# Nine expert tiles get their own plan and begin right after the last out product of attention

## The chip, the cores and the metric

The program runs on one core of one Trainium2 chip. The metric is the device time of one execution in microseconds (us); the time of a kernel is the median of its runs. TensorE multiplies matrices, VectorE, ScalarE and GpSimd do the rest of the arithmetic, SyncE issues most of the transfers. Each engine works through its own list of instructions in order and waits on semaphores for the others.

## The reference

All data is float32. B = 8 batches of S = 256 rows of width D = 256, H = 16 heads of 64, E = 4 experts of hidden width F = 1024.

```
x = x + attention(layernorm(x), ctx)     # layernorm, q/k/v, softmax, w_out, + b_out, * tanh(gate)
xn = layernorm(x)
e = argmax(xn @ Wr + br)                 # one expert for each row
x = x + relu(xn @ We1[e] + be1[e]) @ We2[e] + be2[e]
```

Only the expert that a row has chosen is needed, so a kernel may sort the rows by expert and multiply each row with one expert's weights.

## The kernel before

**Precision.** Every product that feeds the output is done in three: each operand is split into a rounded high part and a rest, and high x high, high x low and low x high are summed (`three`, L1106). The high parts are copies on ScalarE, the rests subtractions on VectorE. A 128x512 piece of a weight is a chunk; the first and the second expert matrix have 16 chunks each (`ffn_hi` L672, `w1_low` and `w2_low` L965 to L971).

**Attention.** A loop runs over 8 batches of 4 quads (`quads`, L322); a quad is four heads. In a quad n TensorE projects q and k for quad n+1, transposes the normalised probabilities of quad n, computes the scores of quad n+1 and then the products with v (`attend`, L1167). Around it ScalarE takes the exponentials (L587) and copies transposed probabilities and high parts out of PSUM, VectorE takes the row maxima (L795), inverse sums and rests, and GpSimd multiplies the probabilities with the inverse sums (`normalise`, L485). The out projection of batch b, the layer norm, the router, the rank of each row among the rows of its expert and the scatter of the rows into a table in DRAM (`send`, L448) are spread over the quads of batches b+1 and b+2. Each expert has a region of that table; `run` holds the next free row of each. The order of all this is written out by hand in each engine's list.

**Between attention and experts.** For the last batch these steps have no later quads to hide in. After the last out product (L1292) come, one after another: residual (L981) and layer norm (L985), xf transposes, router, choice and rank (L1295 to L1299), the places of the rows (L996), the scatter of the last batch (L521), the plan, which turns the counts of the experts into a list of 19 tiles of 128 rows with the expert and the first row of each (L1000 to L1024), the gather of the first two tiles (L403 to L407), and their row norm and transposes (L1072, L1349). SyncE pads the end of each region with empty rows (L386 to L390), so that a last tile that isn't full reads rows that the output ignores. The chunks of w1 and w2 are split into their parts around these steps (L652 and L677 to L685 on ScalarE; L973 to L993, L1027 and L1074 to L1082 on VectorE). The weights w2 and three of the four rows of the first bias are loaded from ScalarE's queue in quad 30 (L663 to L669), the last row and the second bias by SyncE after `phase_a_left` (L393 to L395), as their places in SBUF are still used by attention.

**Expert tiles.** Tile n is step n of each engine (`expert_tiles`, L328). TensorE's step (L1355) is: first half of up of tile n+1 (6 products of 128x512), 8 transposes of the hidden layer of tile n, 2 transposes of the rows of tile n+2, second half of up, and down of tile n (24 products of 128x256). The first down waits for all 16 rests of w2 (L1335). VectorE's step (L1084) is the row norm of tile n+2, bias adds, the rests of the hidden layer and the output sum; GpSimd adds the second bias and scatters the finished rows to the output (L528 to L551); SyncE gathers the rows of tile n+2 (L408 to L411).

Of the kernel before, what the change touches and what calls it, by code (L numbers as in the profile page):

```python
# [17 lines left out]
P = 128  # L18
# [13 lines left out]
NG = NT + E - 1  # L32
RW = D + 3
# [5 lines left out]
def attention_and_routed_ffn(nc, x, ctx, gamma, beta, w_q, w_kv, w_out, b_out, gate,  # L39
# [3 lines left out]
    with es:  # L43
# [29 lines left out]
        w_hi = a_sb("w_hi", [P, CO * CH], F32R)  # L73
        w_lo = a_sb("w_lo", [P, CO * CH], F32R)
# [3 lines left out]
        ct_lo = a_sb("ct_lo", [P, 2 * DC * S], F32R)  # L78
        wo_hi = a_sb("wo_hi", [P, (WCH - CO) * CH], F32R)
        wo_lo = a_sb("wo_lo", [P, (WCH - CO) * CH], F32R)  # L80
        qk_hi_sb = a_sb("qk_hi_sb", [P, QS * 2 * S], F32R)
        qk_lo_sb = a_sb("qk_lo_sb", [P, QS * 2 * S], F32R)
        v_sb = a_sb("v_sb", [P, 2 * TB * CH])
        c_in = a_sb("c_in", [P, TB * D])
        p_sb = a_sb("p_sb", [P, 4 * TB * S])
        pt_sb = a_sb("pt_sb", [P, 4 * TB * S])
        o_hi = a_sb("o_hi", [P, (HP + 2) * S], F32R)
        o_lo = a_sb("o_lo", [P, (HP + 2) * S], F32R)
        xn = a_sb("xn", [P, TB * D])
        xt_f = a_sb("xt_f", [P, DC * S])  # L90
        xf = a_sb("xf", [P, TB * D])
        stage = a_sb("stage", [P, 2 * TB * RW])
        bo_b = a_sb("bo_b", [P, D])
        neg_max = a_sb("neg_max", [P, 4 * TB])
        row_sum = a_sb("row_sum", [P, 4 * TB])
        inv_sum = a_sb("inv_sum", [P, 4 * TB])
        bst = a_sb("bst", [P, TB * 6])
        mv = a_sb("mv", [P, TB * 2])
        rstd = a_sb("rstd", [P, TB])
        var_e = a_sb("var_e", [P, TB])  # L100
        bst3 = a_sb("bst3", [P, TB * 6])
        mv3 = a_sb("mv3", [P, TB * 2])
        var_e3 = a_sb("var_e3", [P, TB])
        rstd3 = a_sb("rstd3", [P, TB])
        empty = xn[:, 0:RW]
        lgb = a_sb("lgb", [P, TB * E])
        best = a_sb("best", [P, TB])
        eq = a_sb("eq", [P, TB * E])
        score = a_sb("score", [P, TB * E])
        top = a_sb("top", [P, TB])  # L110
        hot = a_sb("hot", [P, TB * E])
        rkc = a_sb("rkc", [P, 2 * TB * E])
        off1 = a_sb("off1", [P, E])
        pos4 = a_sb("pos4", [P, TB * E])
        pos4h = a_sb("pos4h", [P, TB * E])
        pos_f = a_sb("pos_f", [P, TB])
        pos_i = a_sb("pos_i", [P, 2 * TB], I32)
        e_w = a_sb("e_w", [P, E])
        upper = a_sb("upper", [P, P])
        ones_pp = a_sb("ones_pp", [P, P])  # L120
# [3 lines left out]

        def f_sb(name, shape, dt=F32):
            return keep(name, shape, dt)


        w1_hi = f_sb("w1_hi", [P, E * DC * F], F32R)
        w2_lo = f_sb("w2_lo", [P, E * FC * D], F32R)  # L130
        w2_raw = w2_lo[:, :].bitcast(F32)
        w2_hi = f_sb("w2_hi", [P, E * FC * D], F32R)
        b1_b = x_all
        assert NT * D == E * F
        b2_b = f_sb("b2_b", [P, E * D])
        ones_e = f_sb("ones_e", [P, E])
        n_f = f_sb("n_f", [P, E])
        n_i = f_sb("n_i", [P, E], I32)
        t_i = f_sb("t_i", [P, E], I32)
        t_f = f_sb("t_f", [P, E])  # L140
        t_inc = f_sb("t_inc", [P, E])
        skip = f_sb("skip", [P, E])
        reg0 = f_sb("reg0", [P, E])
        g_io = f_sb("g_io", [P, NG])
        g_ge = f_sb("g_ge", [P, (E - 1) * NG])
        g_sk = f_sb("g_sk", [P, E * NG])
        g_ex = f_sb("g_ex", [P, NG])
        g_row = f_sb("g_row", [P, NG])
        g_i = f_sb("g_i", [P, NG], I32)
        g_r = f_sb("g_r", [P, NG], I32)  # L150
        xg = f_sb("xg", [P, 2 * RW])
        xfg = f_sb("xfg", [P, 2 * D])
        xgt_hi = f_sb("xgt_hi", [P, 2 * DC * P], F32R)
        xgt_lo = f_sb("xgt_lo", [P, 2 * DC * P], F32R)
        h1 = f_sb("h1", [P, 2 * F])
        h1t_hi = f_sb("h1t_hi", [P, 2 * F], F32R)
        h1t_lo = f_sb("h1t_lo", [P, 2 * F], F32R)
        xb2 = f_sb("xb2", [P, 2 * D])
        idx = f_sb("idx", [P, 2], I32)
        y_sb = f_sb("y_sb", [P, 2 * D])  # L160
# [11 lines left out]
        xt_ps = banks[6:8]  # L172

# [5 lines left out]
        w1_in, w2_in = sem("w1_in"), sem("w2_in")  # L179
# [24 lines left out]
        phase_a_left, empty_row_made = sem("phase_a_left"), sem("empty_row_made")  # L204

        xf_done, hot_done, pos_done = sem("xf_done"), sem("hot_done"), sem("pos_done")
        plan_done, idx_done, xfg_done = sem("plan_done"), sem("idx_done"), sem("xfg_done")
# [42 lines left out]
        def bank_of(jb):  # L250
            return m_ps[jb % 2]

        def wq_ap(w, dc, hp):
            c = (CQ + 2 * dc) * CH + hp * P
            return w[:, c:c + P]

        def wk_ap(w, dc, hp):
            c = (CK + 2 * dc) * CH + hp * P
            return w[:, c:c + P]

        def wv_ap(w, dc, half):
            c = (CV + 2 * dc + half) * CH
            return w[:, c:c + CH]
# [17 lines left out]
        def chunk(w, wo, piece):  # L281

            c, a, z = piece
            return w[:, c * CH + a:c * CH + z] if c < CO else wo[:, (c - CO) * CH + a:(c - CO) * CH + z]
# [1110 lines left out]
```

## Time and profile before

| | |
|---|---|
| median of 3 runs (lowest, highest) | 564.46 us (564.24, 565.05) |
| the profiled execution | 566.87 us |
| its span, first to last instruction | 565.2 us |
| mean granted TensorE clock | 0.970 of full speed |
| busy: TensorE, VectorE, ScalarE, GpSimd | 92%, 64%, 54%, 38% |

The profiled execution took 2.41 us longer than the median; 1.7 us of it lie outside the span. Line numbers in the rows are those of the kernel's code. A row of a timeline gives the start, how long the instructions take together, the engine, the line, what is written and read, and in brackets how long the engine was idle before and what ended that. Two instructions that follow each other overlap by their tails, so that a group's time divided by its count is a better price than the time of one. `bank` is a bank of PSUM, `w_lo` and `w_hi` are chunks of weights, `xg` and `xfg` gathered rows before and after their norm, `PEclk` the granted clock of TensorE in tenths.

### The profile page before, as it was taken

The page shows a single profiled execution, that of the slowest core. Times are in us where ns is not written, and L with a number is a line of the kernel's source. Part 1 is how long each engine was busy: PE and PEld are TensorE (multiplying, and loading weights), DVE is VectorE, ACT ScalarE, POOL GpSimd, SP SyncE. Part 2 cuts the span into 40 slices and gives each one's busy share as a digit, 9 for nine tenths or more (in the row PEclk, how much of TensorE's full clock was granted, in tenths as well). Part 3 has the DMA queues.
Part 4 walks back from the last instruction along what each step waited for, and adds up shares of the span by engine and source line. Part 5 has one row for each costly group of instructions (what it writes and reads, how often), then busy time and mean ns, then how long its engine had stood idle before and what let it go on. Part 6 is the DMA issues. An engine that isn't in the chain of part 4 may idle for free.

```text
span 565.2 us, 11689 instructions
## 1 busy us (share of the span) xinstructions
PE 522.0 (92%) x4202; PEld 455.8 (81%) x4202; DVE 363.4 (64%) x879; ACT 304.8 (54%) x865; POOL 212.2 (38%) x260
## 2 busy tenths in 40 slices
PE   2899999999999999999999999999617999999995
PEld 2678898888888789888888988987516999999994
DVE  3887657656756874776676587466799455555552
ACT  4777666676656766666675666767541111111220
POOL 1254443254352445344445334544220222222331
PEclk9999999999999999999999999998857999999998
DMA  8600061000000000000000000007940011111100
GB/s 271 221 22 1 1 248 69 1 21 0 2 20 21 1 20 20 1 16 25 2 1 20 1 2 21 29 1 249 298 135 11 30 39 39 34 46 39 39 20 16
DMA packets 20566, 29.00 MB, mean 51 GB/s; under 512 B 2335, under 2 KB 17056, under 8 KB 20384
## 3 DMA queue, kind: packets, MB, share of 16 engines
q1 hardware_dynamic: 13488, 14.09, 8.4%
q10 hardware_dynamic: 5344, 9.96, 4.9%
q0 software_dynamic: 1680, 4.22, 2.1%
q8 instruction: 35, 0.57, 0.4%
q14 instruction: 19, 0.16, 0.1%
HBM read 22.06 MB, written 6.60 MB: 51 GB/s over the span
## 4 chain that ended last, share of the span: by engine, by line
PE 88%; DVE 5%; ACT 2%; DMA 2%; issue 1%; POOL 1%; SPq 0%; POOLq 0%; DVEq 0%; ACTq 0%
PE bank L1110 18%; PE bank L1111 17%; PE bank L1112 17%; PE bank L1176 10%; PE bank L1163 10%; PE bank L1149 9%; PE bank L1330 3%; PE bank L1137 2%; PE bank L1199 1%; ACT p_sb L590 1%; DVE w_lo L962 1%; DMA w_lo<-in_w_kv 1%; PE bank L1310 1%; DVE w_lo L745 1%; DMA expert_rows<-stage,pos_i 0%
## 5 line engine op out<-in xcount | busy, mean ns | idle before, releaser
L489 POOL TENSOR_TENSOR p_sb<-p_sb,inv_sum 128x512 f32<-128x512 f32 x128 | 131.7, 1043 | 166.8 <-DVE inv_sum L803 166.8
L590 ACT ACTIVATE p_sb<-bank,neg_max 128x256 f32<-128x256 f32 x256 | 118.9, 478 | 33.4 <-DVE neg_max L797 33.4
L598 ACT ACTIVATE pt_sb<-bank 128x512 f32<-128x512 f32 x128 | 70.2, 605 | 63.1 <-PE bank L1163 62.9
L797 DVE TENSOR_REDUCE neg_max<-bank 128x2 f32<-128x512 f32 x128 | 81.3, 679 | 11.2 <-PE bank L1149 11.2
L792 DVE TENSOR_TENSOR qk_lo_sb<-bank,qk_hi_sb 128x512 fp32r<-128x512 f32 x64 | 44.1, 689 | 57.5 <-ACT qk_hi_sb L585 57.5
L699 ACT ACTIVATE h1t_hi<-bank 128x512 fp32r<-128x512 f32 x38 | 20.7, 596 | 104.9 <-PE bank L1330 104.9
L1163 PE MATMUL bank<-ident,p_sb 128*128 128x128 f32 x512 | 68.0, 276 | 3.3 <-POOL p_sb L489 1.5
L1163 PEld LDWEIGHTS bank<-ident,p_sb 128*128 128x128 f32 x512 | 58.9, 143 | 6.8 <-POOL p_sb L489 4.0
L1176 PE MATMUL bank<-pt_sb,v_sb 128*64 128x256 f32 x512 | 62.3, 385 | 0.0
L590 ACT ACTIVATION_READ_ACCUMULATOR p_sb<-bank,neg_max 128x1 f32 x256 | 53.9, 210 | 0.0
L548 POOL DMA_INDIRECT out_x<-y_sb,idx x19 | 19.1, 1004 | 88.8 <-DVE y_sb L1069 88.8
L585 ACT ACTIVATE qk_hi_sb<-bank 128x512 fp32r<-128x512 f32 x64 | 38.6, 604 | 24.1 <-PE bank L1112 21.7
L1176 PEld LDWEIGHTS bank<-pt_sb,v_sb 128*64 128x64 f32 x512 | 33.9, 136 | 18.0
L1110 PE MATMUL bank<-w_hi,h1t_hi 128*128 x152 | 43.1, 284 | 1.1 <-DVE h1t_lo L1053 1.1
L1111 PE MATMUL bank<-w_lo,h1t_hi 128*128 x152 | 43.0, 283 | 0.0
L1112 PE MATMUL bank<-w_hi,h1t_lo 128*128 x152 | 42.9, 282 | 0.0
L1110 PE MATMUL bank<-xt_hi,w_hi 128*128 128x256 f32 x128 | 42.2, 330 | 0.1
L1149 PE MATMUL bank<-qk_hi_sb 64*128 64x256 f32 x256 | 39.6, 305 | 1.3 <-DVE qk_lo_sb L792 1.3
L1110 PE MATMUL bank<-wo_hi,o_hi 128*128 128x256 f32 x128 | 37.3, 291 | 0.0
L1111 PE MATMUL bank<-wo_lo,o_hi 128*128 128x256 f32 x128 | 36.6, 286 | 0.0
L1112 PE MATMUL bank<-wo_hi,o_lo 128*128 128x256 f32 x128 | 36.5, 285 | 0.0
L1111 PE MATMUL bank<-xt_lo,w_hi 128*128 128x256 f32 x128 | 36.3, 283 | 0.0
(145 smaller groups left out, 1351.5 us busy)
## 6 DMA issues: line engine op xcount, KB each, us to landing
w_lo<-in_we ACTq DMA_DIRECT2D x4, 1024.0 KB, 9.3
w_lo<-in_we ACTq DMA_DIRECT2D x1, 4096.0 KB, 22.8
xg<-expert_rows SPq DMA_DIRECT2D x19, 129.5 KB, 2.1
c_in<-in_ctx SPq DMA_DIRECT2D x8, 256.0 KB, 2.7
expert_rows<-xn SPq DMA_DIRECT2D x5, 388.5 KB, 10.0
x_all<-in_x SPq DMA_DIRECT2D x1, 1792.0 KB, 10.5
w_lo<-in_w_kv SPq DMA_DIRECT2D x3, 512.0 KB, 6.9
x_all<-in_be ACTq DMA_DIRECT2D x1, 1536.0 KB, 7.8
```

The source lines that it names most:

```text
L489: g.tensor_tensor(pv, pv, rs, ALU.mult).then_inc(norm_done, 1)
L585: a.activation(qk_pair(qk_hi_sb, 2 * (n % 2) + k), bank_of(jb)[:, :], ACT.Copy).then_inc(qk_hi, 1)
L590: last = a.activation(p_sb[:, (h * TB + t) * S:(h * TB + t + 1) * S], s_ps[h][:, t * S:(t + 1) * S], ACT.Exp, bias=neg_max[:, h * TB + t:h ...
L598: a.activation(pt_sb[:, h * TB * S:(h + 1) * TB * S], t_ps[h % 2][:, :], ACT.Copy).then_inc(pt_done, 1)
L792: v.tensor_tensor(qk_pair(qk_lo_sb, slot), bank_of(qk_job(n, k))[:, :], qk_pair(qk_hi_sb, slot).bitcast(F32), ALU.subtract).then_inc(m_fre ...
L797: v.tensor_reduce(neg_max[:, h * TB:(h + 1) * TB], s_ps[h][:, :].rearrange("p (t k) -> p t k", t=TB), AX.X, ALU.max, negate=True).then_inc ...
L1110: mm(outp, lh, rh, start=first and k == 0, stop=False)
L1111: mm(outp, lh, rl, start=False, stop=False)
L1112: last = mm(outp, ll, rh, start=False, stop=final and k == n - 1)
L1149: last = mm(s_ps[2 * k + j][:, t * S:(t + 1) * S], q_of(qw, slot, j, t), k_of(kw, slot, j), start=(i == 0), stop=(i == 2))
L1163: last = nc.tensor.transpose(t_ps[h % 2][:, kt * S + t * P:kt * S + (t + 1) * P], p_sb[:, c:c + P], ident[:, :])
L1176: last = mm(o_ps[half(j), k * S:(k + 1) * S], v_sb[:, c:c + DH], pt_sb[:, ((2 * k + j) * TB + kt) * S:((2 * k + j) * TB + kt + 1) * S], st ...
```

## The change

The six batches 0 to 5 have 1536 rows. However these fall on the four experts, at least nine tiles are full: `GE = (1536 - 4 * 127 + 127) // 128 = 9`. The change plans these nine tiles from the counts after batch 5, in batch 7 (`first_plan_a`, `first_plan_b`), and the other ten from the final counts (`second_plan_a`), inside step 4 of the tiles; `taken_tiles` works out what the first plan has used of each expert. The rows of tiles 0 and 1 are gathered and normed in batch 7. TensorE does their transposes ahead of the last out products and goes from the last out product straight to up of tile 0. The layer norm, transposes, router, rank, places and scatter of batch 7 move into steps 1 to 4. For this:

- the splitting of w1 into parts moves into batch 7, over ScalarE, VectorE and, for six chunks, GpSimd; w2's high parts come after the last quad on ScalarE, its rests on VectorE after the last residual and in step 0;
- the layout of SBUF changes, so that the first halves of the q and k weights and the v weights lie where w1's high part goes;
- SyncE loads w2 (one transfer for each expert) and the biases, in an order of its own, and pads the regions after that, ahead of the gather of tile 2;
- the out, transposed, router and rank results of batch 7 go to PSUM banks of their own.

```diff
+BE = B - 2
+GE = (BE * S - E * (P - 1) + P - 1) // P
+GL = NG - GE
...
+            sp.wait_ge(m_free, job(B - 2, "out1") + 1)
+            sp.dma_start(b1_b[:, 0:(E - 1) * F],
+                         be1[0:E - 1].rearrange("e n -> (e n)").partition_broadcast(P)).then_inc(b1_in, 16)
+            load_rows(0, 0)
+            load_rows(1, 1)
+            sp.wait_ge(pv_done, NQ - 2)
+            sp.dma_start(b2_b[:, :], be2.rearrange("e n -> (e n)").partition_broadcast(P)).then_inc(b2_in, 16)
+            sp.wait_ge(m_done, job(B - 1, "v1b") + 1)
+            for e in range(E):
+                sp.dma_start(w2_raw[:, e * FC * D:(e + 1) * FC * D].rearrange("p (c n) -> p c n", n=D),
+                             we2[e].rearrange("(c p) n -> p c n", p=P)).then_inc(w2_in[e], 16)
+            sp.wait_ge(xb_done, B)
+            sp.wait_ge(m_free, job(B - 1, "out1") + 1)
+            sp.dma_start(b1_b[:, (E - 1) * F:], be1[E - 1].partition_broadcast(P)).then_inc(b1_in, 16)
+
             sp.wait_ge(run_done, 1)
             for e in range(E):
                 row = sp.value_load(run_i[0:1, e:e + 1], min_val=0, max_val=ROWS - PAD)
                 pad(bass.ds(row, PAD), PAD)
...
+                if last and gq in W1_POOL:
+                    pool.wait_ge(s_done, 4 * n + 1)
+                    for i in W1_POOL[gq]:
+                        ffn_lo(i)
                 for h in range(4):
                     normalise(n, h)
...
+            W1_ONCE = {0: (), 1: (3,), 2: (8,), 3: (12, 13)}
+            W1_MORE = {0: (0,), 1: (4, 5), 2: (9, 10), 3: ()}
+            W1_LAST = {0: (1, 2), 1: (6, 7), 2: (11,), 3: (14, 15)}
...
+            def taken_tiles():
+
+                link(v.tensor_scalar(skip[:, :], t_inc[:, :], float(GE), None, ALU.min))
+                v.memset(taken[:, E:E + 1], 0.0)
+                v.tensor_copy(taken[:, 0:1], skip[:, 0:1])
+                link(v.tensor_tensor(taken[:, 1:E], skip[:, 1:E], skip[:, 0:E - 1], ALU.subtract))
+                link(v.tensor_tensor(skip_c[:, :], taken[:, 1:E + 1], taken[:, 0:E], ALU.subtract))
+                link(v.tensor_scalar(skip_c[:, :], skip_c[:, :], float(P), float(REG), ALU.mult, ALU.add))
+                link(v.tensor_scalar(t_inc[:, 0:1], taken[:, 0:1], float(P), None, ALU.mult))
+                link(v.tensor_scalar(g_base[:, :], g_base[:, :], t_inc[:, 0:1], None, ALU.add))
...
+            W1_EARLY = {0: (), 1: (), 2: (6, 7), 3: (10,)}
...
+                if last:
+                    w1_low(*W1_EARLY[gq])
                 inverse_sums(n, 2)
...
+                    if last:
+                        taken_tiles()
+                        tile_norm(0, 0, 0)
+                        tile_norm(1, 1, 0)
+                        w1_low(9)
+                if gq == 3 and last:
+                    w1_low(11)
...
             for t in range(TB):
                 residual(B - 1, t, job(B, f"out{t}"))
             ex = expert_of(0)
+            w2_low(0, 2)
+            dve.wait_ge(b1_in, 32)
             h_bias(0, 0, ex, 0)
+            w2_low(2, 3)
             h_bias(0, 0, ex, 1)
+            w2_low(3, 5)
...
             def step(n, par, n_half, last):
                 two_ahead = n + 2 < NG
                 if two_ahead:
                     tile_norm(n + 2, par, n_half + 1)
+                early(n)
                 if not last:
...
                     h_bias(n + 1, 1 - par, nxt, 0)
+                if n == 0:
+                    w2_low(5, 7)
                 ht_low(n, par, 0)
                 ht_low(n, par, 1)
+                if n == 0:
+                    w2_low(7, 10)
                 if two_ahead:
                     xg_low(n + 2, par)
                 if not last:
                     h_bias(n + 1, 1 - par, nxt, 1)
+                late(n)
                 y_add(n, par, n_half)
```

`early` holds the moments of batch 7 in step 1, its logits and choice in step 3 and `second_plan_a` in step 4; `late` holds the last six rests of w2 in step 0, its norm in step 1, the copy of its transposes in step 2, its ranks and places in step 3 and the second list in step 4. On TensorE the router stands at the head of step 3, the transposes of batch 7 and the rank after the row transposes of steps 2 and 3.

## Rows read from the trace of the kernel before

**Rows 1.** The page: busy tenths and granted clock, 40 slices of 14.1 us.

```profile
PE   2899999999999999999999999999617999999995
PEclk9999999999999999999999999998857999999998
```

**Rows 2.** Chain that ended last, in order: start us, us, what, xcount.

```profile
401.62 0.49 DVE stage L786
423.77 0.79 PE bank L1110
...
442.10 0.87 PE bank L1330 x8
448.82 0.87 PE bank L1330 x8
```

**Rows 3.** TensorE's timeline, 401 to 438 us; brackets: idle before, and releaser.

```profile
405.20 1.11 PE L1137 MATMUL bank<-ident,xf 128*128 128x128 f32 x4 [3.62 <-DVE xf L734]
421.37 1.09 PE L1310 MATMUL bank<-ident,xfg 128*128 128x128 f32 x4 [10.00 <-DVE xfg L1062]
434.54 0.44 PE L1310 MATMUL bank<-ident,xfg 128*128 128x128 f32 x2 [3.31 <-DVE xfg L1062]
437.42 0.41 PE L1112 MATMUL bank<-w_hi,h1t_lo 128*128 x1
437.63 0.41 PE L1110 MATMUL bank<-w_hi,h1t_hi 128*128 x1
```

**Rows 4.** Windows: length, busy (x) of each engine, granted clock, DMA share, GB/s.

```profile
402.00:418.00 16.00, 3.98 (x16) 3.43 (x16) 12.77 (x56) 9.34 (x18) 5.14 (x9) 0.58 0.82 208
418.00:430.00 12.00, 7.31 (x22) 5.59 (x23) 10.76 (x19) 0.77 (x2) 2.27 (x4) 0.56 0.16 46
```

**Rows 5.** TensorE's timeline in batches 6 and 7: xf transposes and router.

```profile
382.57 0.63 PE L1137 MATMUL bank<-ident,xf 128*128 128x128 f32 x4
347.42 1.05 PE L1199 MATMUL bank<-wr_c,xt_f 128*128 128x4 f32 x8
```

**Rows 6.** Timelines of ScalarE, TensorE and VectorE in quads 29 to 31.

```profile
371.90 1.08 ACT L598 ACTIVATE pt_sb<-bank 128x512 f32<-128x512 f32 x2
373.79 1.95 PE L1176 MATMUL bank<-pt_sb,v_sb 128*64 128x256 f32 x16
378.25 0.69 DVE L792 TENSOR_TENSOR qk_lo_sb<-bank,qk_hi_sb 128x512 fp32r<-128x512 f32 x1 [0.32 <-ACT qk_hi_sb L585]
379.39 0.36 PE L1110 MATMUL bank<-xt_hi,w_hi 128*128 128x256 f32 x1
385.01 1.89 DVE L797 TENSOR_REDUCE neg_max<-bank 128x2 f32<-128x512 f32 x3 [0.80 <-PE bank L1149]
```

**Rows 7.** VectorE: timeline rows, and the line of the row norm (min/median/max ns).

```profile
412.64 0.16 DVE L1000 TENSOR_TENSOR n_f<-run,reg 128x4 f32<-128x4 f32 x1
413.72 0.16 DVE L1006 TENSOR_TENSOR_SCAN t_inc<-ones_e,t_f 128x4 f32<-128x4 f32 x1
429.86 4.30 DVE L962 TENSOR_TENSOR w_lo<-w_lo,w_hi 128x512 fp32r<-128x512 f32 x7
435.00 1.28 DVE L1053 SCALAR_TENSOR_TENSOR h1t_lo<-bank,h1t_hi 128x512 fp32r<-128x512 f32 x2
L1062 DVE TENSOR_SCALAR xfg<-xg x19: 403/406/933, 420.3 to 541.9; 128x256 f32<-128x256 f32 x19
```

**Rows 8.** GpSimd's normalisation and VectorE's places in batch 7; the latter's line.

```profile
344.13 1.04 POOL L489 TENSOR_TENSOR p_sb<-p_sb,inv_sum 128x512 f32<-128x512 f32 x1 [0.58 <-DVE inv_sum L803]
344.55 0.64 DVE L863 TENSOR_TENSOR pos<-rkc,run 128x4 f32<-128x4 f32 x1
L863 DVE TENSOR_TENSOR pos<-rkc,run x8: 150/634/635, 153.1 to 411.6; 128x4 f32<-128x4 f32 x8
```

**Rows 9.** DMA: the pads' line, and the page's gathers (KB each, us to landing).

```profile
DMA to landing us min/median/max: 4.5/10.0/10.7
xg<-expert_rows SPq DMA_DIRECT2D x19, 129.5 KB, 2.1
```

More of the change, by code:

```diff
@@ L928, in body @@
                     ffn_norm_b(b - 1)
-                if gq == (1 if last else 3) and b >= 2:
+                if gq == (0 if last else 3) and b >= 2:
                     dve.wait_ge(m_free, job(b, "rk0") + 1)
                     places(b - 2)
+                if gq == 1 and last:
+                    first_plan_b()
                 if n + 1 < NQ:
@@ L935, in body @@
                     split_lo(OUT[gq])
+                if gq == 0 and last:
+                    first_plan_a()
                 if gq == 0 and not last:
@@ L942, in body @@
                     ffn_norm_a(b - 1, job(b, "out1"))
+                if gq == 1 and last:
+                    w1_low(5)
                 if gq == 2:
@@ L955, in body @@
                         choose(job(b, "lg"))
-            quads(body)
-            def ffn_lo(lo, hi, c, hi_done, done):
-                dve.wait_ge(hi_done, c + 1)
-                v.tensor_tensor(ffn_chunk(lo, c), ffn_chunk(lo, c).bitcast(F32), ffn_chunk(hi, c).bitcast(F32),
-                                ALU.subtract).then_inc(done, 1)
-            def w1_low(a, z):
-                for c in range(a, z):
-                    ffn_lo(w1_lo, w1_hi, c, f1_hi_done, f1_lo_done)
-            def w2_low(a, z):
-                for c in range(a, z):
-                    ffn_lo(w2_lo, w2_hi, c, f2_hi_done, f2_lo_done)
@@ L973, in _ @@
-            w1_low(0, 2)
-            dve.wait_ge(rk6_done, 1)
-            link(v.tensor_copy(rkc[:, :], s_ps[0][:, 0:2 * TB * E]))
-            places(B - 2)
-            v.tensor_copy(run_i[:, :], run[:, :]).then_inc(run_done, 1)
-            w1_low(2, 3)
-            out_low(NQ - 1)
-            w1_low(3, 6)
-            for t in range(TB):
-                residual(B - 1, t, job(B, f"out{t}"))
-            v.memset(b2_b[:, 0:1], 0.0).then_inc(phase_a_left, 1)
-            ffn_norm_a(B - 1, job(B, "out1"))
@@ L1287, in _ @@
             quads(body)
-            project_out_pairs(job(B, "out0"), 0, 1, HP - 4, HP - 2)
-            project_out_pairs(job(B, "out1"), 1, 1, 0, HP - 2)
-            pe.wait_ge(ol_done, NQ)
-            for t in range(TB):
-                project_out_pairs(job(B, f"out{t}"), t, 1, HP - 2, HP).then_inc(m_done, 1)
-            pe.wait_ge(xf_done, B)
-            transposes(job(B, "tf"), xf[:, :])
-            router(B)
-            pe.wait_ge(m_free, job(B, "rk") - 1)
-            rank(B - 1, bank_of(job(B, "rk"))).then_inc(m_done, 1)
-            def expert_of(n):
-                return pe.value_load(g_i[0:1, n:n + 1],
-                                     min_val=0, max_val=E - 1)
             def x_in_tile(n, par):
```

517 lines of the change are left out of this document (306 added, 211 removed).

## The prediction, made before the change was run

> **What bounds the kernel now.** I read the slices of the page first [rows 1]. TensorE is at nine tenths nearly everywhere; the exception is slices 31 and 32 (about 410 to 438 us), and the granted clock falls with it. So one stretch is not TensorE-bound, between the last out product of attention and the expert tiles. The chain of waits [rows 2] says what fills it: from 401.62 us it runs over VectorE (residual), GpSimd, a scatter and a gather of rows, and the copies of w2, until it is back on TensorE at 442.10, the transposes of tile 1's hidden layer. From there the same piece returns every 448.82 − 442.10 = 6.72 us: TensorE is full and nothing else counts. TensorE's own timeline [rows 3] shows what it lacks: 3.62 us for the last xf, 10.00 us for the first rows, 3.31 us before the row transposes of tile 2, while VectorE runs seven copies of w2 in a row, 429.86 to 434.16 [rows 7]. The window from 402 to 418 [rows 4] holds 3.98 us of matmul in 16, at a clock of 0.58. I use two fixed points: the start of the residual that follows the last product (401.62) and the transposes of tile 1 (442.10). The change can act on what lies between, and on batch 7 ahead of it.
>
> **What it would be without any new wait.** After the last product TensorE has, for tile 0, up (12 products), one whole step, and the first half of up of tile 1. A step of 6.72 is 0.87 for the hidden transposes [rows 2], 0.22 for two row transposes (half of the 0.44 at half clock in rows 3), 24 products of down at 0.118 (16 products of that width run 1.95 with their tail, rows 6) or 2.83, and two halves of up, which leaves 1.40 for each. So tile 1's transposes could begin at 401.5 + 0.44 (four row transposes, moved ahead of the last products) + 2.80 + 6.72 + 1.40 = 412.9, 29.2 us early. The last router now sits inside the tiles, on a full TensorE: transposes 0.63, router 1.05 for eight small products [rows 5], rank four such, 0.5; less the tails that overlap (some 0.15 each) about 1.75. That leaves 27.4 us. Four things eat into it.
>
> **One: batch 7 gets longer.** Sixteen copies each of w1_hi and w1_lo, two plans and two row norms now run inside it.
> - ScalarE: two copies stand ahead of the evacuations of the last two transposed heads of quad 29. Those evacuations took 371.90 to 372.98, and attend began at 373.79 [rows 6]: cover 0.8 us. Two copies take 1.08 (two 128x512 activations, same row), so attend is 0.3 late.
> - VectorE, quad 30: two w1_lo copies stand ahead of qk_low of quad 31. One copy costs 4.30 / 7 = 0.61 [rows 7]. qk_low ended at 378.94, and the projection that needs its bank began at 379.39 [rows 6]: cover 0.45. With the wait on GpSimd below it is 0.75 to 1.55 late, the 0.3 included; I take 1.1.
> - VectorE, end of quad 30: ahead of the maxima of quad 31 come taken_tiles (eight small ones; six that wait for the one before at 0.2 each, from 412.64 to 413.72 for six such [rows 7], the rest 0.15: 1.35), two row norms (0.41 by their row, 0.75 for both) and a copy (0.61): 2.7. VectorE was idle 0.80 before those maxima at 385.01 [rows 6], so 1.9 are added. Nothing covers them: TensorE has only the old router there, and idled already.
> - The last quad: two more copies before the last two inverse sums and before the logits; 0.3.
> - GpSimd and VectorE hold each other up. A 4-column add of two SBUF operands takes 0.150 us when alone and 0.635 when it meets the normalisation [rows 8]: it began at 344.55 and ended at 345.19, the normalisation at 345.17. I add 0.5 for the second row norm meeting GpSimd's copy of w1; bounds 0 and 1.04, one such piece.
> - The first plan's two halves and the places of batch 5 sit where VectorE waits for ScalarE; GpSimd's six copies (three, two, one; a 128x512 operation is 1.04, rows 8) run while ScalarE makes the exponentials. Zero; up to 1.04 if the scan meets a copy of GpSimd [rows 8].
> With the row transposes (0.44) the sum is 1.1 + 1.9 + 0.3 + 0.5 + 0.44 = 4.2 us. The last product ends at about 405.7 (403.5 to 407.5).
>
> **Two: w2_lo still stands in front of the first down product.** That product waits for all sixteen w2_lo copies, and every one is still on VectorE after the residuals. Residuals 0.6; 16 x 0.61 = 9.7; four bias adds and two ht_low at 0.61 (1.28 for two is the row) = 3.7; one row norm and one xg_low 0.7 [rows 7]; two loads of an expert number and one meeting with GpSimd, an estimate, 1.0. Sum 15.7, so f2_lo is complete at 405.7 + 15.7 = 421.4. TensorE has done all it can (up 0, up 1, transposes) about 7.3 us after its last product, at 413.0, and waits 8.4 us. w2_hi is ready by then: w2 no longer loads beside the first bias load, and ScalarE has little else. The stall of 10 us is replaced by one of 8, two tiles further on.
>
> **Three: the clock.** After such stalls rows 1 show it at half, and products of down come at 0.21 instead of 0.118 [rows 3]. Before, up of tile 0 began at 423.77 [rows 2]; the window from 418 to 430 has a mean clock of 0.56 [rows 4], which is half speed but for the last 1.4 us, so the half clock lasted until about 428.5, 4.5 to 4.8 us of work. So down of tile 0 costs 4.9 instead of 2.8.
>
> **Four: DMA order on SyncE.** The gather of tile 2 now stands behind the pads of the four regions. A pad took 10.0 us to land in the crowd and 4.5 alone; a gather takes 2.1 [rows 9]. Pads should issue between 401 and 405, the gather lands by 408 to 411, and VectorE asks at 405.7 + 5 = 410.7. I cost it at nothing; the other end is 4 us, as the row norm of tile 2 is ahead of ten w2_lo copies. The second plan, send and gather of tile 9 have five steps of 6.72 of room, and its small operations sit in VectorE's idle third of each step; zero, up to 1 us per step for steps 1 to 4.
>
> **Sum.** Tile 1's transposes: 421.4 + 4.9 + 1.4 = 427.7, against 442.10: 14.4 early. Minus 1.75 for the moved router: 12.6 us. On the profiled execution, 566.87 (span 565.2 and 1.7 around it), that is 554.3. That execution lies 2.4 above the median of 564.46, so the forecast by the median is **551.9**.
>
> **Rivals.**
> A, the forecast: 548 to 555.5.
> B, w2_lo does not hold TensorE up, as the description suggests. Then tile 1's transposes come at 405.7 + 2.8 + 6.72 + 1.4 = 416.6, and the time is 564.46 − 25.5 + 1.75 = 541; 537 if batch 7 is not longer either. Against it: VectorE's queue is in order, and its 9.7 us of copies have only two more adds' worth of gaps. 0.11.
> C, VectorE and GpSimd block each other through batch 7. Six w1_lo copies of VectorE fall among normalisations; if each waits a whole one (1.04 us [rows 8]), 6.2 us, of which 0.9 is counted: 557. The late gather gives 556. For it: row 8 itself. Against it: a copy fits between two normalisations where these wait for inverse sums. 0.23.
> The Trainium skill, "SBUF — State Buffer", section "SBUF: two separate sides", states the rule behind it: the port pair of VectorE and GpSimd is an exclusive lock held for a whole instruction when VectorE has two SBUF inputs, and the loser fully blocks. By that rule, the trace agrees: 0.635 against 0.150.
> D, slower. The row norms of tiles 0 and 1 now stand on VectorE ahead of the maxima of quad 31. Should the first gather land late, its lateness goes one for one into the end of attention. VectorE gets there at about 386; the gain is used up when the rows land at 386 + 12.6 = 398.6, and at 402 the time is 568. For it: SyncE sits in order behind the 1.5 MB bias load. Against it: the plan is ready by 371, and the gather's row says 2.1 us. 0.05.
> E, the first plan comes so late that TensorE waits as before: 564.5, within 0.2%. 30 us of room speak against it. 0.03.
>
> **Numbers.** A 0.58, B 0.11, C 0.23, D 0.05, E 0.03. About 0.2% (1.1 us) is what the measurement can tell from nothing. A, B and C are faster: 0.92; E same: 0.03; D slower: 0.05. The range leaves out most of B, the far end of C, and D and E: 546.5 to 557.5.
>
> **What would show it.** Right: TensorE idle for about 8 us once, before the first down product, released by the last w2_lo copy; no wait on rows or xf; last out product near 405 to 406; maxima of quad 31 near 388 to 389 instead of 385.01; half clock after the stall; steps of 6.72 from tile 1, three of them 0.3 to 1.05 longer. Wrong: a first down product right behind up; a wait on xg anywhere; VectorE's w1_lo copies of 1 us and more, which would be C.

## The result, and the profile after

The changed kernel takes 561.27 us (median of five runs, 560.06 to 561.92) against 564.76 for the kernel before on the same chip; the ratio is 0.9924, with a 95% interval of 0.9907 to 0.9941. It is faster, by 3.5 us. The forecast was 551.9 with a range of 546.5 to 557.5: the sign held, the gain is little more than a quarter of the 12.6 us forecast, and the time lies above the range. The profiled execution took 560.77 us, with a span of 558.8 and a mean clock of 0.985.

The page after, busy tenths and granted clock in 40 slices (14.0 us each):

```profile
PE   3899999999999999999999999988785989999995
PEclk9999999999999999999999999999797999999998
```

Against [rows 1] the hole is shallower and has moved: its worst slice holds 5 tenths where one held 1. But slices 27 and 28 (363 to 391 us), inside batch 7, stand at 8, where the kernel before had nines. TensorE's timeline after (start, duration, what; in brackets the idle time before, and who ended it; PE is TensorE, DVE VectorE, POOL GpSimd, ACT ScalarE):

```profile
395.82 2.97 PE L1287 MATMUL bank<-ident,p_sb 128*128 128x128 f32 x12 [3.11 <-DVE o_lo L876]
...
425.29 0.55 PE L1234 MATMUL bank<-w_hi,h1t_hi 128*128 x1 [7.76 <-DVE w_lo L1039]
431.35 1.03 PE L1444 MATMUL bank<-ident,h 128*128 128x128 f32 x8
...
457.69 0.36 PE L1234 MATMUL bank<-w_hi,h1t_hi 128*128 x1 [1.51 <-DVE h1t_lo L1142]
462.03 1.03 PE L1444 MATMUL bank<-ident,h 128*128 128x128 f32 x8
```

The second and third line have the form that was forecast: one wait of 7.76 us ahead of the first down product, ended by a w2_lo copy, and tile 1's hidden transposes behind it, which in [rows 3] came after waits of 3.62, 10.00 and 3.31 us. The first line is new: 3.11 us in the last quad, where before TensorE waited 0.54 for the same o_lo. So is the fourth, in tile step 4. VectorE's timeline after shows where the first comes from:

```profile
361.74 4.11 DVE L927 CAST t_f<-t_i 128x4 f32<-128x4 int32 x1
...
366.15 1.89 DVE L863 TENSOR_REDUCE neg_max<-bank 128x2 f32<-128x512 f32 x3
...
376.36 1.88 DVE L863 TENSOR_REDUCE neg_max<-bank 128x2 f32<-128x512 f32 x3
...
380.14 2.65 DVE L1031 TENSOR_TENSOR w_lo<-w_lo,w_hi 128x512 fp32r<-128x512 f32 x2
...
389.32 1.21 DVE L967 TENSOR_SCALAR g_base<-g_base,t_inc 128x10 f32<-128x10 f32 x1
...
391.81 1.88 DVE L863 TENSOR_REDUCE neg_max<-bank 128x2 f32<-128x512 f32 x3
...
409.61 0.48 DVE L852 SCALAR_TENSOR_TENSOR stage<-bank,tanh_c,stage 128x256 f32<-128x256 f32 x1 [0.23 <-PE bank L1236]
```

A cast of four columns, in the first half of the first plan, takes 4.11 us; in tile step 4 the same line takes 0.17. Two copies of w1 take 2.65 (two beside nothing take 1.28), and an operation on ten columns 1.21. GpSimd's timeline at the same moments:

```profile
362.06 3.76 POOL L550 TENSOR_TENSOR w_lo<-w_lo,w_hi 128x512 fp32r<-128x512 f32 x3
...
379.76 2.48 POOL L541 TENSOR_TENSOR p_sb<-p_sb,inv_sum 128x512 f32<-128x512 f32 x2
...
389.21 1.28 POOL L550 TENSOR_TENSOR w_lo<-w_lo,w_hi 128x512 fp32r<-128x512 f32 x1 [4.23 <-PE bank L1273]
```

The cast ends at 365.85, when GpSimd's third copy does (365.82), and the ten columns at 390.53 with GpSimd's copy (390.49). The two w1 copies fared otherwise. The first ran from 380.14 to 381.35 and waited only until the first normalisation ended (380.79); it went ahead of the second normalisation, which then took 1.48 instead of 1.03 and held the second copy until 382.24. The maxima, which read a matmul bank, are not held: they run at 0.63 each in all three quads, although quad 30's stand beside GpSimd's w1 copies (from 377.28).

From the first residual of quad 28 (357.20 after, 357.50 before) to four later points on VectorE, in us, this is what batch 7 cost. The clock is the mean granted clock of the 14 us up to the last out product; 1.00 stands for 2.4 GHz, half of it for 1.2. The kernels below the first two are the experiments of the next section. The marks and the clock are those of one profiled execution each, the time is the median; the two lie up to 2.1 us apart (e6 was profiled at 555.79).

| kernel | maxima quad 29 | quad 30 | quad 31 | second residual, last batch | clock | time |
|---|---|---|---|---|---|---|
| before | 4.48 | 16.20 | 27.51 | 44.12 | 0.88 | 564.76 |
| changed | 8.95 | 19.16 | 34.61 | 52.41 | 0.77 | 561.27 |
| e9_gap | 6.49 | 17.04 | 32.49 | 50.82 | 0.76 | 559.70 |
| e2_plan_early | 4.48 | 16.78 | 32.22 | 49.64 | 0.79 | 558.14 |
| e4_norms_late | 8.96 | 19.64 | 32.43 | 49.86 | 0.88 | 557.49 |
| e1_no_pool_copies | 5.13 | 16.78 | 30.03 | 46.59 | 0.88 | 557.48 |
| e7_no_v_copies | 8.96 | 18.59 | 32.37 | 48.6 | 0.88 | 556.48 |
| e6_all | 4.48 | 16.77 | 29.58 | 47.5 | 1.00 | 553.65 |
| e10_all_two | 4.49 | 16.78 | 28.30 | 45.6 | 1.00 | 551.42 |

The prediction had +0.3 at quad 30's maxima, +3.5 at quad 31's, +4.2 at the last out product. Measured: +2.96, +7.10, +8.29.

### The profile page after: what moved, and what is told of

Read it like the earlier page. It is cut to its first block, busy times and chain, and to the rows that moved or that the text cites. A ratio compares the mean times of both kernels' runs of the same rounds, so it can differ in the third digit from the quotient of the medians.

```text
span 558.8 us, 11714 instructions
## 1 busy us (share of the span) xinstructions
PE 521.3 (93%) x4202; PEld 454.7 (81%) x4202; DVE 369.3 (66%) x887; ACT 304.1 (54%) x865; POOL 220.2 (39%) x266
## 4 chain that ended last, share of the span: by engine, by line
PE 83%; DVE 9%; ACT 3%; issue 1%; DMA 1%; POOL 1%; DVEq 0%; POOLq 0%; SPq 0%
PE bank L1234 18%; PE bank L1235 16%; PE bank L1236 16%; PE bank L1300 9%; PE bank L1287 9%; PE bank L1273 8%; PE bank L1444 3%; PE bank L1261 2%; ACT p_sb L647 2%; DVE w_lo L1039 2%; PE bank L1323 1%; DMA w_lo<-in_w_kv 1%; DVE w_lo L1031 1%; DVE t_f L927 1%; POOL p_sb L541 1%
## 5 line engine op out<-in xcount | busy, mean ns | idle before, releaser
L1287 PE MATMUL bank<-ident,p_sb 128*128 128x128 f32 x512 | 69.4, 279 | 7.9 <-DVE o_lo L876 5.3
L1234 PEld LDWEIGHTS bank<-w_hi,h1t_hi 128*128 128x128 f32 x152 | 29.9, 197 | 12.4 <-issue 11.7
L1273 PE MATMUL bank<-qk_lo_sb,qk_hi_sb 64*128 64x256 f32 x256 | 36.1, 278 | 0.0
```

Of the source, the lines that this page charges most:

```text
L1234: mm(outp, lh, rh, start=first and k == 0, stop=False)
L1273: last = mm(s_ps[2 * k + j][:, t * S:(t + 1) * S], q_of(qw, slot, j, t), k_of(kw, slot, j), start=(i == 0), stop=(i == 2))
L1287: last = nc.tensor.transpose(t_ps[h % 2][:, kt * S + t * P:kt * S + (t + 1) * P], p_sb[:, c:c + P], ident[:, :])
```

## The experiments

The readings that were to be told apart: that VectorE and GpSimd shut each other out (the port), that VectorE simply has more work in batch 7 (the work), and, for the rest of the stretch, which of VectorE's blocks holds TensorE. The kernel before gave medians of 564.63 to 565.25 us on the chips of the experiments, so their times are compared directly; the changed kernel is 561.27 (and 560.84 in e11). In the edits shown, type casts and lines that only name a chunk are left out.

**The kernel before once more (e0).**

> The kernel before, unchanged, profiled a second time. Its first profiled execution took 566.87 us, 2.1 over the median of 564.76 of its timed runs, while the profiled execution of the changed kernel (560.77) lies 0.5 under its median of 561.27. Theory 1: the first profile was a long execution, and 2 us of the 6.1 that the two profiles differ by are not the change; then this profile takes 564 to 565.5 us, and a stretch of its trace is about 2 us shorter than in the first. Rival: profiling always costs this kernel 2 us; then it takes 566.5 to 567.5.

565.77 us, one run: between the two ranges that were expected, so neither theory holds as it was put. Its trace differs from that of [rows 2] in the very stretch that the change rebuilds: in the last 14 us to its last out product the clock is 1.00 instead of 0.88, its second residual comes 42.8 us after quad 28's first instead of 44.12, and its tile 1 transposes start at 439.68, not 441.94. A wait of 1.00 us for the rows of tile 3 gives half of that back. So part of what the execution of 566.87 us had over its median lay where the prediction measured its gain.

**GpSimd's six w1 copies left out (e1).** The low parts of six w1 chunks are then not formed.

```
 def ffn_lo(i):
     pool.wait_ge(f1_hi_done, i + 1)
-    g.tensor_tensor(lo, lo, ffn_chunk(w1_hi, ...), ALU.subtract).then_inc(f1_lo_done, 1)
+    pool.sem_inc(f1_lo_done, 1)
```

> The changed kernel with GpSimd's six copies of w1's rests left out (so six chunks keep their raw values). Port theory: these copies, three in a row of 1.25 us each, hold VectorE's small cast of the first plan for 4.1 us and hold other operations with two SBUF operands in quads 29 to 31; without them the maxima of quad 29 come about 4 us earlier, the last out product about 4 us earlier (405.5 instead of 409.6), and the time is 556 to 558. Work theory: VectorE's and ScalarE's own added work in batch 7 sets its length and the wait only takes the place of another; then the last out product moves by less than 1.5 us and the time is 560 to 561.5.

557.48 us (555.83 to 557.60), ratio 0.9868 [0.9836, 0.9900]. VectorE has exactly the work that it has in the changed kernel, and 3.8 us go away. So VectorE's and ScalarE's added work is not the whole loss; GpSimd's copies cost the kernel time without any engine waiting for their results. But leaving them out does two things. It takes away what held VectorE, and it frees GpSimd's own list: in quad 30 the normalisations begin 1.44 us after the first inverse sum in the changed kernel (379.76 after 378.32), as two w1 copies stand ahead of them, and 0.08 us after it in e1, and TensorE waits 0.79 us for them there, not here. The next two experiments, which leave out no work, tell the two apart for quad 29.

**The first plan's first half moved (e2).** All work is kept; first_plan_a runs right behind the places of batch 5, ahead of the two waits of quad 28, before GpSimd's three copies start.

```
                 places(b - 2)
+            if gq == 0 and last:
+                first_plan_a()
...
-            if gq == 0 and last:
-                first_plan_a()
```

> The changed kernel with the first half of the first plan moved directly behind the places of batch 5, in VectorE's idle 1.6 us before qk_low of quad 29, ahead of GpSimd's copies; nothing left out. Port theory: the cast takes 0.17 us instead of 4.11, the maxima of quad 29 come 4 us earlier; the other meetings stay. TensorE had some 2 us of room there, so the last out product comes 2 to 3 us earlier and the time is 558 to 559.5. Work theory: as before, within 0.8 us of 561.3.

558.14 us (557.68 to 558.30), ratio 0.9880 [0.9848, 0.9912]: 3.1 us for moving 1.1 us of small operations. Timelines of VectorE and, last line, GpSimd:

```profile
359.51 0.17 DVE L927 CAST t_f<-t_i 128x4 f32<-128x4 int32 x1
361.77 1.89 DVE L863 TENSOR_REDUCE neg_max<-bank 128x2 f32<-128x512 f32 x3 [0.39 <-PE bank L1273]
...
362.16 3.77 POOL L550 TENSOR_TENSOR w_lo<-w_lo,w_hi 128x512 fp32r<-128x512 f32 x3
```

The cast is at 0.17, and quad 29's maxima are back at 4.48 us, as before the change. GpSimd's three copies now stand beside the maxima, which read a bank, and hold nothing; they themselves take 1.26 each, as when they held the cast.

**A gap between GpSimd's copies (e9).** Nothing moved, one wait added.

```
     for k, i in enumerate(W1_POOL[gq]):
+        if gq == 1 and k == 1:
+            pool.wait_ge(mx_done, 4 * n + 1)
         ffn_lo(i)
```

> The changed kernel with one wait more: GpSimd's second and third w1 copy of quad 29 wait until VectorE's first maxima of quad 29 are done. No work is moved or left out. If the 128x4 cast waited 4.11 us because three copies stood in a row on GpSimd and each took the port again, it now waits for the first alone: 1.2 to 1.6 us, the maxima of quad 29 begin 2.2 to 2.7 us earlier, and the time falls to 558.6 to 559.6 us (changed kernel: 561.27). If the cast's time has another cause (the integer operand, a load of code), or the amount of work is what counts, it still takes about 4.1 us and the time stays within 560.7 to 561.8 us; if the copies put behind the maxima hold the normalisations instead, the gain is at most 1 us: 560.3.

559.70 us (558.23 to 560.08), ratio 0.9892 [0.9859, 0.9925], 0.1 above the range expected. VectorE, then GpSimd:

```profile
362.22 1.64 DVE L929 CAST t_f<-t_i 128x4 f32<-128x4 int32 x1
364.17 1.89 DVE L865 TENSOR_REDUCE neg_max<-bank 128x2 f32<-128x512 f32 x3
...
362.55 1.28 POOL L550 TENSOR_TENSOR w_lo<-w_lo,w_hi 128x512 fp32r<-128x512 f32 x1
364.94 2.56 POOL L550 TENSOR_TENSOR w_lo<-w_lo,w_hi 128x512 fp32r<-128x512 f32 x2 [1.11 <-DVE neg_max L865]
```

The cast ends with the first copy (363.86 against 363.83). So it waits for as many copies as GpSimd has in a row, and neither an integer operand nor a load of code is its price. Adding a wait made the kernel 1.6 us faster. The maxima of quad 29 gained 2.46 us as expected, the last residual only 1.59: between quad 31's maxima and there 18.33 us passed instead of 17.80.

**The block between quads 30 and 31 moved (e4).**

```
-            taken_tiles()
-            tile_norm(0, 0, 0)
-            tile_norm(1, 1, 0)
-            w1_low(9)
-    if gq == 3 and last:
-        w1_low(11)
...
             choose(job(b, "lg"))
+    if gq == 3 and last:
+        tile_norm(0, 0, 0)
+        tile_norm(1, 1, 0)
+        w1_low(9, 11)
...
     if n == 2:
         xf_evacuate(job(B, "tf"), B)
+        taken_tiles()
```

> The eight small operations of taken_tiles, the two row norms and two of VectorE's own w1 copies are taken from between quads 30 and 31 and put behind the last choice of batch 7 (taken_tiles into tile step 2). If what they cost is that quad 31's maxima start late (they ran from 388.26 to 391.81 ahead of them, 3.5 us, with one 10-column operation held 1.21 us by a GpSimd copy), the second residual of the last batch comes 2 to 3 us earlier and the time is 558.3 to 559.3 us (changed kernel: 561.27). If it is the sum of VectorE's work up to the first down product that counts, wherever it stands, only the 1.5 and 0.5 us in which VectorE idles behind the choice are filled, and the time is 560.0 to 561.3 us.

557.49 us (557.13 to 558.05), ratio 0.9878 [0.9861, 0.9895]: 3.8 us, more than either reading gave. VectorE's timeline, and the window of the 14 us to the last out product (its columns as in [rows 4]):

```profile
389.53 1.89 DVE L863 TENSOR_REDUCE neg_max<-bank 128x2 f32<-128x512 f32 x3 [0.80 <-PE bank L1271]
...
392.90:406.90 14.00, 12.41 (x91) 11.02 (x91) 12.21 (x31) 12.69 (x31) 8.10 (x10) 0.88 0.89 314
```

The maxima wait 0.80 us for TensorE again, as in [rows 6], and TensorE's wait in quad 31 falls from 3.11 to 0.53. The clock of that stretch is 0.88. In the changed kernel the same window reads:

```profile
395.50:409.50 14.00, 13.35 (x89) 11.84 (x90) 10.90 (x28) 12.47 (x29) 8.18 (x10) 0.77 0.70 234
```

There it is 0.77, but these two traces give the clock little of the gain: of the 2.55 us by which the last residual comes earlier in e4, 2.18 are there at quad 31's maxima already. The two profiled executions differ by 2.7 us (560.77 and 558.05), as the first reading had it; why the medians differ by 1.1 more is not shown. What the moved operations cost where they now stand does not show either.

**VectorE's own w1 copies of batch 7 left out (e7).** Six low parts are not formed; GpSimd's six are.

```
+def w1_none(*some):
+    for i in some:
+        dve.wait_ge(f1_hi_done, i + 1)
+        dve.sem_inc(f1_lo_done, 1)
...
-        w1_low(*W1_EARLY[gq])
+        w1_none(*W1_EARLY[gq])
...
-        w1_low(5)
+        w1_none(5)
```

Pieces 9 and 11 in the same way.

> Leaves out six of VectorE's own w1 copies in batch 7 (pieces 5, 6, 7, 9, 10 and 11 of the low part of w1; the six of GpSimd stay), so that the weights' low parts are incomplete. If GpSimd's copies alone are the loss, as the run without them had it (-3.8 us), VectorE's own cost what the prediction gave them, 1.5 to 2.0 us: 559.3 to 559.8 us. If the work on VectorE is the loss, each of the six costs its 0.6 us and the time that GpSimd's normalises held it (two for 2.65, one for 1.28): 3.6 to 5.5 us: 555.8 to 557.7 us.

556.48 us (555.49 to 557.93), ratio 0.9871 [0.9849, 0.9893]: 4.8 us, inside what the second reading gave, and against the first: VectorE's copies cost more than the prediction's terms. The reading "port alone" for the whole loss falls. Six bare copies are 3.6 us; the other 1.2 fit what the copies were held (two took 2.65, one 1.28), but this run does not separate the two. The cast still takes 4.11 there (quad 29's maxima at 8.96), so this loss and that of e2 lie side by side.

**The second plan a step later (e5).**

```
 def early(n):
-    if n == 4:
-        second_plan_a()
...
 def late(n):
     if n == 4:
+        second_plan_a()
+    if n == 5:
         rows_of(1, E, g_base, GL)
```

> The second plan's first half goes from the front of tile step 4 to its end, and its second half from the end of step 4 to that of step 5. If the 8.50 us of step 4 come from the scan that waits 0.98 us while GpSimd adds the expert bias, and from the eight operations ahead of the hidden bias, step 4 falls to 7.2 us or less and the time to 559.8 to 560.3 us (changed kernel: 561.27). If the operations cost as much wherever they stand, step 5 takes what step 4 gives back and the time stays at 561.0 to 561.5. If the later plan makes tile 9's gather late, the time rises above 562.

559.88 us (558.06 to 560.66), ratio 0.9912 [0.9886, 0.9938], as the first reading had it. In the changed kernel step 4 looks like this, on VectorE and, last line, GpSimd:

```profile
454.40 0.98 DVE L975 TENSOR_TENSOR_SCAN t_inc<-ones_e,t_f 128x4 f32<-128x4 f32 x1
456.16 0.69 DVE L1129 TENSOR_TENSOR h<-bank,x_all 128x512 f32<-128x512 f32 x1 [0.78 <-DVE t_inc L975]
...
454.70 0.65 POOL L582 TENSOR_TENSOR xb<-xg,b_b 128x256 f32<-128x256 f32 x1
```

The scan (0.16 in [rows 7]) ends with GpSimd's add of the bias, the hidden bias stands behind it, and TensorE waits 1.51 us: hidden transposes at 453.53 and 462.03, a step of 8.50. In e5 TensorE has

```profile
455.18 1.03 PE L1444 MATMUL bank<-ident,h 128*128 128x128 f32 x8
461.93 1.03 PE L1444 MATMUL bank<-ident,h 128*128 128x128 f32 x8
```

6.75, the length of every later step, step 5 included. The operations are free once nothing of the step waits behind them.

**All sixteen w2 copies left out (e3).** The low part of w2 is not formed.

```
-    v.tensor_tensor(lo, lo, ffn_chunk(w2_hi, c), ALU.subtract).then_inc(f2_lo_done, 1)
+    dve.sem_inc(f2_lo_done, 1)
```

> The changed kernel with VectorE's sixteen copies of w2's rests left out (w2's low part keeps raw values). Theory of the first down product: TensorE's idle 7.8 us before it goes, and the half clock behind it with it; time 7.8 + 2 = 9 to 10.5 us shorter, 551 to 552.5. Rival: another wait stands right behind it, the gather of tile 2 behind the pads, or the high parts of w2 on ScalarE; then TensorE still idles 3 us or more there and the time is 555 or more.

554.22 us (552.39 to 554.72), ratio 0.9799 [0.9763, 0.9835]. TensorE ahead of the first down product, and VectorE's row norm of tile 2:

```profile
419.30 0.36 PE L1233 MATMUL bank<-w_hi,h1t_hi 128*128 x1 [1.94 <-DVEq L1039]
...
415.03 0.41 DVE L1051 TENSOR_SCALAR xfg<-xg 128x256 f32<-128x256 f32 x1 [1.29 <-DMA xg<-expert_rows]
```

TensorE's wait falls from 7.76 to 1.94: w2_lo it was. The time lies between the two readings, 1.7 us above the first and 0.8 below the rival's: other waits do stand close behind. VectorE meets the gather of tile 2 1.29 us too early once the copies are gone, TensorE is released from VectorE's list (DVEq) behind it, and ScalarE's last high parts of w2 end only at 418.13.

**Four w2 copies to GpSimd (e8).** GpSimd stood idle from 409.4 to 431.

```
     tile_x(0, 0, 0)
+    for c in range(8, 12):
+        pool.wait_ge(f2_hi_done, c + 1)
+        g.tensor_tensor(lo, lo, ffn_chunk(w2_hi, c), ALU.subtract).then_inc(f2_lo_done, 1)
...
-    w2_low(7, 10)
+    w2_low(7, 8)
...
-    w2_low(10, FCH)
+    w2_low(12, FCH)
```

> Four of the sixteen w2_lo copies, pieces 8 to 11, go from VectorE to GpSimd, which stands idle from 409.4 to 431 us in the trace of the changed kernel; they follow its second small copy there. If VectorE is short of work time alone, its chain to the first down product loses 4 x 0.60 = 2.4 us and the time falls to 558.5 to 559.3 us (changed kernel: 561.27). If the two engines shut each other out, GpSimd's four run in a row for 5.0 us from about 409.4, VectorE's first w2 copy (410.99) waits until about 414.4, 3.4 us, with the hidden bias of tile 0 behind it: the chain becomes some 1 us longer and the time is 561.3 to 562.8 us.

563.82 us (562.07 to 564.80, ten runs), ratio 0.9968 [0.9950, 0.9986]: 2.5 us slower than the changed kernel, beyond the bad end of what was expected. VectorE, GpSimd, and two lines of TensorE:

```profile
412.00 4.40 DVE L1044 TENSOR_TENSOR w_lo<-w_lo,w_hi 128x512 fp32r<-128x512 f32 x2 [0.92 <-issue]
...
409.63 4.99 POOL L613 TENSOR_TENSOR w_lo<-w_lo,w_hi 128x512 fp32r<-128x512 f32 x4
414.59 0.63 POOL L582 TENSOR_TENSOR xb<-xg,b_b 128x256 f32<-128x256 f32 x1
...
417.25 0.71 PE L1239 MATMUL bank<-w_hi,xgt_hi 128*128 x1 [3.95 <-DVE h L1134]
427.98 0.55 PE L1239 MATMUL bank<-w_hi,h1t_hi 128*128 x1 [5.02 <-DVE w_lo L1044]
```

VectorE's first two copies take 4.40 instead of 1.29: they get through only behind GpSimd's four and the bias add that follows these (until 415.22). From the second residual to the last w2 copy pass 17.3 us, 1.7 more than the changed kernel's 15.5, with a quarter of the copies gone. An idle GpSimd was no help to VectorE with these copies.

**The moves together (e6).** e2, e4's with only w1 copy 9 behind the choice, e5's, and copies 10, 11 and 12 put behind the last out_low.

> The first plan's first half right behind the last places of quad 28, taken_tiles in tile step 2, the row norms and one w1 copy behind the last choice, three more w1 copies behind the last out_low, the second plan at the ends of steps 4 and 5. If each of the costs is a wait of its own place (the cast held by GpSimd's copies 3.1 us as measured, quad 31's late maxima 2 to 3, step 4 1.0 to 1.5), they add: 553.5 to 555.5 us, some 6 to 8 us under the changed kernel. If VectorE's chain of work to the first down product is the bound once the cast is free, only the 3.1 and the 1.0 to 1.5 of step 4 remain: 556.5 to 557.5 us.

553.65 us (552.93 to 555.79), ratio 0.9808 [0.9790, 0.9826]: 7.6 us under the changed kernel. The gains nearly add (3.1, 3.8 and 1.4 make 8.3, and three more copies were moved), and the clock of the last 14 us is 1.00.

**Three more copies of VectorE placed (e10).** In e6 the copies 6 and 7 of quad 30 still take 2.66 beside two normalisations that take 2.48.

```
-    W1_EARLY = {0: (), 1: (), 2: (6, 7), 3: ()}
+    W1_EARLY = {0: (), 1: (), 2: (), 3: (6,)}
...
         ffn_norm_b(b - 1)
+    if gq == 2 and last:
+        w1_low(7)
...
             ffn_columns(b - 1)
+        if last:
+            w1_low(9)
```

Copy 10 takes 9's place behind the choice.

> The kernel with all four moves, and three of VectorE's own w1 copies of batch 7 put elsewhere: piece 7 into the 0.41 us in which VectorE waits for qk_hi in quad 30, piece 9 into the 0.80 us ahead of quad 31's maxima, piece 6 behind the out_low of quad 31, where VectorE waits 0.22 and 0.75 us. In the trace of that kernel pieces 6 and 7 run together for 2.66 us beside two normalisations of GpSimd (0.60 each when alone). If the engines' shutting each other out is what is left of the loss in quad 30, and VectorE's sum of work sets the first down product, the time falls by 1.2 to 2.5 us: 551.2 to 552.5 us (that kernel: 553.65). If the copies only meet other normalisations there, the gain is under 0.7: 553 to 554.

551.42 us (549.76 to 552.16, six runs), ratio 0.9766 [0.9734, 0.9797]: faster by 13.5 us than the kernel before, the best version found. VectorE, GpSimd and TensorE:

```profile
380.58 0.68 DVE L1031 TENSOR_TENSOR w_lo<-w_lo,w_hi 128x512 fp32r<-128x512 f32 x1
384.56 1.89 DVE L863 TENSOR_REDUCE neg_max<-bank 128x2 f32<-128x512 f32 x3 [0.21 <-PE bank L1274]
...
376.44 4.08 POOL L541 TENSOR_TENSOR p_sb<-p_sb,inv_sum 128x512 f32<-128x512 f32 x4
...
416.48 0.55 PE L1235 MATMUL bank<-w_hi,h1t_hi 128*128 x1 [7.58 <-DVE w_lo L1039]
```

One copy is at its bare 0.68, four normalisations at 1.02 each, and quad 31's maxima begin 28.30 us after quad 28's residual, 0.8 later than before the change. What is left is the wait for w2_lo.

**The changed kernel once more (e11).**

> The changed kernel once more, unchanged, beside the kernel before and beside the best version on one chip. Expected: 560.3 to 561.6 us and a ratio of 0.991 to 0.994 to the kernel before. If the profiled execution of before (566.87 us, 2.1 over its median) and not the stretch itself made the 6.1 us between the two traces, this profile too lies within 1 us of its median, and the gain stays at 3 to 4.5 us.

560.84 us (560.26 to 562.44, eight runs), ratio 0.9930 [0.9905, 0.9955]: the gain is 4.0 us here. Its profiled execution, 562.44, lies 1.6 above its median, not within 1: that part of the expectation missed. It shows the cast at 4.11 and the 3.1 us wait again; its second residual comes 53.27 us after quad 28's first, not 52.41, and its stretch from the first down product to tile 1 takes 6.56 us at a clock of 0.62 where the other took 6.06 at 0.68.

## Why the prediction missed the size, point by point

**The sum, term by term.** From the 12.6 us forecast to the 3.5 measured: 3.8 are gone at tile 1's transposes (in the timelines 431.35 after and 441.94 before: 10.6 early, where 14.4 was forecast; all of it is batch 7, the other terms of that sum held), 2.0 in tile steps 1 to 4, 0.3 in the twelve full steps behind them, which take 6.745 instead of the 6.72 of [rows 2], 0.4 from there to the end (0.3 of it outside the span), and 2.6 between profiled executions and medians (566.87 is 2.1 over the median of its own comparison, 560.77 is 0.5 under its). 12.6 − 3.8 − 2.0 − 0.3 − 0.4 − 2.6 = 3.5.

**One, batch 7: the step that failed.** Its 4.2 us measured 8.3. Its largest error is its last item, the first plan's halves at "zero; up to 1.04 if the scan meets a copy of GpSimd". It was right that a small operation of the plan would meet GpSimd, and wrong in what a meeting costs: one operation of GpSimd, as in [rows 8], where GpSimd had but one at the time. Here it had three, and the cast waited 4.11 us, of which 2.1 to 2.4 reach quad 30's maxima (e9, e2). The terms of quad 30 and its end (1.1 without the 0.3 counted already, 1.9 and 0.5: 3.2) measured 4.14 from maxima to maxima. Of these e4 gave back 2.7 and e10's other copies 1.3: the two copies took 2.65 rather than 1.2, and the 10-column operation 1.21 rather than 0.2. The 1.1 held no wait on GpSimd, though it was said to: two copies of 0.61 less a cover of 0.45 are 0.77, and the 0.3 makes 1.07. And GpSimd's own six copies, which the prediction had run at no cost beside the exponentials, pushed its normalisations onto VectorE's two copies (e1). The last stretch, forecast at 0.74, measured 1.19. One slip of reading changed nothing: the prediction's slices 31 and 32 are 30 and 31 of [rows 1]; its times, 410 to 438 us, are right.

**A consequence that the sum did not have.** Section "Three" priced half clock only behind the wait for w2_lo. Behind TensorE's new 3.11 us in quad 31 the clock fell as well, to 0.50 from 395.8 to 399.0 us, and the last 14 us have 0.77, where e6 and e10, with 0.53 in place of that wait, have 1.00. The wait alone does not decide it: e4 with 0.53 and e7 with 2.51 both have 0.88, and the kernel before had 0.88 in one execution and 1.00 in the other. Nor did it cost much here: the last stretch missed its forecast by 0.45 us in all.

**Two and three held.** From the second residual to the end of w2_lo 15.5 us (forecast 15.7); the wait 7.76 (8.4); down of tile 0, at half clock until about 429.2, from 425.29 to 429.96, 4.67 (4.9). e3 shows that w2_lo, and not the next wait in line, held TensorE for most of it. Rival B falls with it.

**Four: the DMA order held, the second plan did not.** No engine waits for xg in the changed kernel; e3 shows the margin to be small, since without the copies the gather is 1.29 us late. The second plan, "zero, up to 1 us per step", cost 1.75 us in one step (e5), above its bound; this is the second term that failed. The moved transposes, router and rank cost 1.32 in step 2 and 0.45 in step 3, 1.77 together (forecast 1.75).

**The forecast by the median.** The prediction took its gain from an execution of 566.87 us and subtracted it whole from the median of 564.46. e0 shows the part that the change replaces, from quad 28's residual to tile 1, about 2 us shorter than in that execution (82.5 against 84.4), 1.0 of which it loses again two tiles on. So some of the excess could not be gained from the median.

**Rivals.** C, at 0.23, named the right lock but not what it would hold, and its 557 was still too low. It counted six meetings of VectorE's copies at 1.04 us each; measured, the two of quad 30 were held by 1.4 us together and one in quad 31 by 0.6. And it left out the small operations that meet GpSimd's run of copies. The Trainium skill, "SBUF — State Buffer", section "Who interferes with whom", names the operations: copies, casts and tensor_scalar of VectorE can contend for the shared port pair when their operands meet certain conditions, while tensor_reduce on this chip never contends, and an operation with at most one input in SBUF, outside the two-port modes, does not either. The trace agrees: the cast was held (4.11 against 0.17), the operation on ten columns was (1.21), the maxima beside three copies were not (0.63 each). Where that section has the loser blocked for the other's whole instruction, the trace shows both that, for a VectorE copy between two normalisations, and more: the cast was blocked for three instructions. D and E fall: the first gathers were in time, and the plan was.

## What to carry to other kernels

Before an engine's small operations are placed in a gap, read what GpSimd will be doing there, and how its operations follow each other: behind GpSimd's copies a meeting cost the whole run of them here, among its normalisations one. Put GpSimd's big SBUF operations beside VectorE work that reads matmul banks, and VectorE's SBUF-to-SBUF work where GpSimd waits; in this kernel the same work, placed so and with the second plan moved, took 9.4 us less (551.42 against 560.84 on one chip). And when a sum ends in a median, take the base from more than one profiled execution, above all where a clock that falls behind waits is part of it.

## What was not expected of the hardware

A VectorE operation of 0.17 us, whose row begins 0.3 us ahead of three GpSimd operations of 1.25, ended behind the third: it never got in between them, and in e8 a copy stood 3.1 us behind four copies and an add. Between two normalisations of GpSimd a VectorE copy did get in, in quads 30 and 31 of the changed kernel and in quad 30 of e6. That it is the port pair that GpSimd's copies hand on from one to the next is an inference from these times; no run here tells which side of it, reading or writing, was held, nor why the normalisations, whose second operand is a broadcast column, let go.

GpSimd's 128x512 copies take 1.25 us whether they hold VectorE up or not, and its normalisations 1.03 alone and 1.48 when a VectorE copy got in ahead.

How long the clock stays low behind a wait differs between executions of one kernel: 6.06 us at 0.68 and 6.56 at 0.62 for the same products. Together with the last 14 us of attention (0.88 against 1.00 in two executions of the kernel before) that is some 1 to 2 us between runs of one kernel; what decides it stays open.
